# Attention of a head group placed between the projections of the next group, in the last block of a linear-attention layer

**Profile.** One profiled execution on the slowest core, in us unless ns is written; L12 is line 12 of the kernel. 1 busy time (PEld: TensorE's weight loads), 2 busy tenths in 40 slices (PEclk: granted clock), 3 DMA queues, 4 the chain that ended last, 5 costly groups with the idle time before them and its releaser, 6 DMA issues.

```text
span 2930.2 us, 32810 instructions; the slowest of 8 cores (2921.5 to 2930.2 us)
## 1 busy us (share of the span) xinstructions
PE 2630.9 (90%) x12480; PEld 1195.3 (41%) x12480; DVE 819.6 (28%) x1233; ACT 605.8 (21%) x579; POOL 121.4 (4%) x236
## 2 busy tenths in 40 slices
PE   5999969999999999876576999999999999999997
PEld 2444424444444334343232444444444444444443
DVE  1222212222222222358552030212212131211217
ACT  0100000000000000122112413324241413324240
POOL 0110000000000000000000100000000000000000
PEclk9999989999999999978788999999999999999999
DMA  9887982352241122343627833535262443525232
GB/s 153 164 169 180 156 145 80 84 121 92 89 107 59 65 65 51 51 130 79 173 79 164 158 66 72 101 58 101 48 110 44 85 74 72 101 53 101 49 58 115
DMA packets 148871, 287.48 MB, mean 98 GB/s; under 512 B 107376, under 2 KB 107504, under 8 KB 136176
## 3 DMA queue, kind: packets, MB, share of 16 engines
q0 software_dynamic: 32720, 167.92, 33.0%
q1 hardware_dynamic: 116000, 117.46, 14.1%
HBM read 377.75 MB, written 41.94 MB: 143 GB/s over the span
## 4 chain that ended last, share of the span: by engine, by line
PE 81%; DVE 7%; ACT 4%; issue 4%; DMA 3%; another core or an unknown queue 1%; DVEq 0%; SPq 0%; ACTq 0%; POOL 0%; POOLq 0%
PE ps L188 19%; PE ps L211 15%; PE ps L316 14%; PE ps L323 14%; PE ps L341 13%; PE ps L291 2%; ACT t1s L569 2%; DVE k L373 2%; DMA su<-wuT 1%; DMA x<-xT 1%; PE ps L203 1%; PE ps L222 1%; DVE acc L536 1%; PE ps L200 1%
## 5 line engine op out<-in xcount | busy, mean ns | idle before, releaser
L188 PE MATMUL ps<-x,wk 128*128 128x512 bf16 x2560 | 572.8, 383 | 50.8 <-DMA wk<-wkT 23.2
L316 PE MATMUL ps<-xq,rg 128*128 128x512 bf16 x2048 | 468.0, 382 | 18.5 <-ACT rg L623 14.9
L323 PE MATMUL ps<-xq,ru 128*128 128x512 bf16 x2048 | 462.9, 379 | 2.6 <-ACT ru L629 2.6
L341 PE MATMUL ps<-rd,pg 128*128 128x512 bf16 x2048 | 444.5, 379 | 7.6 <-DVE acc L536 5.5
L211 PE MATMUL ps<-wv,x 128*128 128x512 bf16 x2048 | 447.2, 379 | 0.0
L188 PEld LDWEIGHTS ps<-x,wk 128*128 128x128 bf16 x2560 | 248.9, 99 | 353.6 <-issue 65.8
L569 ACT ACTIVATE t1s<-ps,cols 128x512 f32<-128x512 f32 x160 | 109.9, 687 | 1113.1 <-PE ps L200 1108.0
L521 DVE TENSOR_TENSOR pg<-ps,gs 128x512 bf16<-128x512 f32 x128 | 88.5, 692 | 810.4 <-PE ps L323 779.8
L316 PEld LDWEIGHTS ps<-xq,rg 128*128 128x128 bf16 x2048 | 201.5, 98 | 264.5 <-issue 26.2
L341 PEld LDWEIGHTS ps<-rd,pg 128*128 128x128 bf16 x2048 | 199.9, 98 | 250.9 <-issue 10.9
L323 PEld LDWEIGHTS ps<-xq,ru 128*128 128x128 bf16 x2048 | 200.4, 98 | 244.4 <-issue 3.1
(11 more groups left out here) (71 smaller groups left out, 788.4 us busy)
## 6 DMA issues: line engine op xcount, KB each, us to landing
sg<-wgT POOLq DMA_DIRECT2D x64, 512.0 KB, 5.7
su<-wuT POOLq DMA_DIRECT2D x64, 512.0 KB, 5.7
sd<-wdT POOLq DMA_DIRECT2D x32, 1024.0 KB, 9.9
wv<-wv_bf SPq DMA_DIRECT2D x12, 2048.0 KB, 8.7
wk<-wk_bf SPq DMA_DIRECT2D x48, 512.0 KB, 3.3
x<-xT POOLq DMA_DIRECT2D x8, 2048.0 KB, 20.5
wk<-wkT POOLq DMA_DIRECT2D x16, 512.0 KB, 7.8
wv<-wvT POOLq DMA_DIRECT2D x4, 2048.0 KB, 33.9
```

Of the source, the lines that this page charges most:

```text
L188: m = e.matmul(PS[2 * (uu % 2) + half][:, :], wk_v[uu % 4][:, dt, :], xh_v[hf % 3][:, dt, :], start=(dt == 0), stop=(dt == 15))
L316: m = e.matmul(PS[k % 2][:, :], rg_v[rr][:, dt, :], xq_v[:, half * 4:(half + 1) * 4, dt, :], start=(dt == 0), stop=(dt == 15))
L323: m = e.matmul(PS[2 + k % 2][:, :], ru_v[rr][:, dt, :], xq_v[:, half * 4:(half + 1) * 4, dt, :], start=(dt == 0), stop=(dt == 15))
L341: m = e.matmul(PS[4 + c % 4][:, :], pg_v[rg % 2][:, rt, tt * 128:(tt + 1) * 128], rd_v[dslot(rg, os_)][:, rt, :], start=(rt == 0), stop=(r ...
```

**Starting point.**

| what | us |
|---|---|
| time, median of 3 runs | 2925.97 (2925.94 to 2934.89) |
| the profiled execution's own time | 2931.71 |
| its span in the trace (slowest core) | 2930.2 |
| TensorE busy in the span | 2630.9 (90%) |
| VectorE / ScalarE busy | 819.6 / 605.8 |
| 0 to 73: TensorE busy, DMA share | 38.2, 0.98 |
| 73 to 366: TensorE busy, DMA share | 271.3, 0.84 |
| 366 to 440: TensorE busy, DMA share | 48.5, 0.80 |
| 600 to 1300: TensorE busy, DMA share | 628.1, 0.31 |
| 1440 to 1510: TensorE busy, granted clock | 45.8, 0.81 |
| 1650 to 1720: TensorE busy, granted clock | 70.0, 1.00 |
| a half head's activation (L569), product (L373) | 0.687, 0.751 each |
| attention matmuls of 25 quads after 1300 (L253, L268, L270, L278) | 9.4 + 15.7 + 16.2 + 11.4 = 52.7 |

**Task.**

```python
q, k, v = proj(wq), proj(wk), proj(wv)                # per head, 128 wide
q = (q @ fq1_w.T + fq1_b) * (q @ fq2_w.T + fq2_b)
k = (k @ fk1_w.T + fk1_b) * (k @ fk2_w.T + fk2_b)
o = causal_linear_attention(q * dk**-0.5, k, v)       # running state sum of k^T v, masked scores inside a chunk
o = o * rsqrt(mean(o * o) + eps) * norm_w             # per head
x = layernorm(x + o @ wo.T)
xq = activation_quant(rms_norm(x))                    # per token, 8 bits
p = silu(xq @ sign(W_g).T) * (xq @ sign(W_u).T)       # 8192 wide
x = layernorm(x + p @ sign(W_d).T)
```

**Change tried.** The program of every engine is put in a new order, and the buffers follow it.

- The last block projects, for each group of four heads, K, then Q, then V (windows 12 to 15: 16 half heads of K and Q, 8 V tiles). The Q pass after the blocks is gone.
- While group g + 1 is projected, the eight quads of group g run between its half heads and V tiles: after every third step in windows 13 and 14, after every second in window 15. Three quads of the last group run at the end of window 15, five among the first output tiles.
- All projections share three PSUM banks in turn; the feature maps have one bank each, and the maps of a half head come two half heads later, one half at a time. Scores, output and state update have one bank each (before: two). Output tiles have five banks (before: two).
- K2, q2 and v are held for two groups, not for all 16 heads. Quads run over the eight chunks of a group, so each needs the state of the one before it.
- All 32 output tiles come after the projections. The layer norm is cut in two parts on VectorE (`ln_stats`, `ln_quant`), and the second comes after the first output tile of the next token tile.
- The sync queue transposes each group's K in the last block too and each quad's output by itself (32 transposes instead of 8). The copies of the K weights for the next window stay on it, among these transposes.

```diff
 # tensor engine
+            def bank(n):
+                return PS[(n - 1) % 3]
+            def fmap(s_, half):
+                n = fmn(s_, half)
+                ...
+                e.wait_ge(S["pev"], pt["h", s_, half])
+                if n > 1:
+                    e.wait_ge(S["t1"], n - 1)
+                e.matmul(PS[3][:, :], fT[:, f0:f0 + 128], src, start=True, stop=True).then_inc(S["fm"], 1)
+                if n > 1:
+                    e.wait_ge(S["k2"], n - 1)
+                e.matmul(PS[4][:, :], fT[:, f0 + 128:f0 + 256], src, start=True, stop=True).then_inc(S["fm"], 1)
+            def scores(n):
+                g, pr = n // 8, n % 8
+                e.wait_ge(S["k2"], fmn(48 + 8 * g + 7, pr // 4))
+                if n > 0:
+                    e.wait_ge(S["msk"], n)
+                ...
+            def quad(n):
+                ...
+                e.wait_ge(S["pev"], pt["v", 12 + g, pr])
+                e.wait_ge(S["msk"], n + 1)
+                e.wait_ge(S["sbr"], n + 1)
+                if n > 0:
+                    e.wait_ge(S["orm"], n)
+                ...
+                e.wait_ge(S[f"ktT{g % 2}"], ktt(12 + g))
+                if n > 0:
+                    e.wait_ge(S["state"], n)
+                ...
+            def otile(no):
+                ...
+                e.wait_ge(S["pev"], PALL + no - 4 if no >= 5 else PALL)
+                for j in range(16):
+                    m = e.matmul(PS[no % 5][:, :], ofm_v[tt // 4][:, tt % 4, j, :], wo_v[os_][:, j, :],
+                                 start=(j == 0), stop=(j == 15))
+            for w in range(16):
+                hs = heads(w)
+                nh = 2 * len(hs)
+                for j in range(nh + 8):
+                    if j < nh:
+                        head(hs[j // 2], j % 2)
+                    else:
+                        vtile(w, j - nh)
+                    if 2 <= j < nh + 2:
+                        fmap(hs[(j - 2) // 2], j % 2)
+                    if quad_after(w, j) is not None:
+                        quad(quad_after(w, j))
+                    if scores_after(w, j) is not None:
+                        scores(scores_after(w, j))
+                if 1 <= w <= 12:
+                    totals(w - 1)
+            e.wait_ge(S["k2"], 160)
+            for no in range(32):
+                otile(no)
+                n = quad_in_out(no)
+                if n is not None:
+                    quad(n)
+                    if n < 31:
+                        scores(n + 1)
-            for w in range(16):
-                for i in range(4):
-                    head(4 * w + i)
-                    if i > 0:
-                        fmap(4 * w + i - 1)
-                wv_landed(e, w)
-                vtile(w, 0)
-                fmap(4 * w + 3)
-                for tt in range(1, 8):
-                    vtile(w, tt)
-                if 1 <= w <= 12:
-                    totals(w - 1)
-            for uu in range(64, 80):
-                head(uu)
-                if uu > 64:
-                    fmap(uu - 1)
-            fmap(79)
-            smm(0)
-            for n in range(32):
-                if n + 1 < 32:
-                    smm(n + 1)
-                okv(n)
-                if n >= 8 and n % 2 == 1:
-                    k = (n - 8) // 2
-                    otile(k // 4, k % 4)
-            for k in range(12, 32):
-                otile(k // 4, k % 4)
 # vector engine, in a window
+                    if j < nh:
+                        evac(hs[j // 2], j % 2)
+                    else:
+                        vevac(w, j - nh)
+                    n, nn = quad_after(w, j), scores_after(w, j)
+                    if n is not None:
+                        state_add(n)
+                    if nn is not None:
+                        msk(nn)
+                    if n is not None:
+                        red(n)
+                    if 2 <= j < nh + 2:
+                        feat(hs[(j - 2) // 2], j % 2)
+                    if n is not None:
+                        norm(n)
+                    if w == 15 and j == 22:
+                        nw(0)
 # vector engine, output tiles
+            for no in range(32):
+                tt = no // 4
+                oadd(no)
+                n = quad_in_out(no)
+                if n is not None:
+                    state_add(n)
+                    if n < 31:
+                        msk(n + 1)
+                    red(n)
+                if n is not None:
+                    norm(n)
+                if no % 4 == 0 and tt > 0:
+                    ln_quant(tt - 1)
+                if no % 2 == 0 and no <= 12:
+                    nw(no // 2 + 1)
+                if no % 4 == 3:
+                    ln_stats(tt)
+            ln_quant(7)
 # scalar engine
-                else:
-                    e.wait_ge(S["lnd"], 8 * LD)
+                elif n == 1:
+                    e.wait_ge(S["lnd"], 8 * LD)
+                else:
+                    e.wait_ge(S["kvmm"], 32)
                 e.sign(rg_[n % 2][:, :], sg[n % 2][:, :]).then_inc(S["gsg"], 1)
 # sync queue
+            for w in range(16):
+                if w < 12:
+                    for s_ in heads(w + 1)[:4]:
+                        if s_ >= 16:
+                            load_wc(s_)
+                if w == 13:
+                    e.wait_ge(S["pmm"], pt["v", 11, 7])
+                if w == 15:
+                    e.wait_ge(S["wocast"], 64)
+                    e.wait_ge(S["pmm"], pt["v", 14, 7])
+                    load_wo(0)
+                    for n in range(16, 20):
+                        o_tr(n)
+                q0 = 8 * (w - 13)
+                if 13 <= w < 15:
+                    for n in range(q0, q0 + 3):
+                        o_tr(n)
+                k_tr(w)
+                if 13 <= w < 15:
+                    for n in range(q0 + 3, q0 + 5):
+                        o_tr(n)
+                if 12 <= w < 15:
+                    for s_ in heads(w + 1)[:4]:
+                        load_wc(s_)
+                if 13 <= w < 15:
+                    for n in range(q0 + 5, q0 + 8):
+                        o_tr(n)
+                if 4 <= w + 2 < 16:
+                    load_vc(w + 2)
+            for n in range(20, 24):
+                o_tr(n)
+            e.wait_ge(S["pmm"], pt["h", 79, 1])
+            load_wo(1)
+            e.wait_ge(S["pmm"], pt["v", 15, 3])
+            load_wo(2)
+            o_tr(24)
+            o_tr(25)
+            e.wait_ge(S["pmm"], pt["v", 15, 7])
+            load_wo(3)
+            load_xr(0)
+            o_tr(26)
+            load_xr(1)
+            o_tr(27)
+            load_xr(2)
```

More of the change, by code:

```diff
@@ L1 @@
+import collections
 import contextlib
@@ L23 @@
         + [f"kst{i}" for i in range(4)] + [f"vst{i}" for i in range(2)] + ["wocast"]
[L24 to L27, removed]
+        + ["pmm", "pev", "fm", "t1", "k2", "ktT0", "ktT1"] + [f"wo{i}" for i in range(4)]
+        + ["smm", "msk", "sbr", "omm", "kvmm", "state", "sq", "red", "rcp", "srt", "orm", "oT0", "oT1", "ofm"]
+        + ["ust"] + [f"xr{i}" for i in range(4)] + [f"yst{i}" for i in range(4)]
         + ["lnd", "lna", "xqT"]
@@ L69, in build_nc @@
         wk_v = [w[:, :].rearrange("p (d j) -> p d j", j=128) for w in wk]
[L70 to L74, removed]
+        k2 = [at(f"k2_{i}", oB + i * 8 * KB, 4096, BF16) for i in range(2)]
+        k2_v = [k[:, :].rearrange("p (pr h c) -> p pr h c", h=4, c=128) for k in k2]
+        q2 = [at(f"q2_{i}", oB + (2 + i) * 8 * KB, 4096, BF16) for i in range(2)]
+        q2_v = [q[:, :].rearrange("p (pr h c) -> p pr h c", h=4, c=128) for q in q2]
+        v = [at(f"v{i}", oC + i * 8 * KB, 4096, BF16) for i in range(2)]
+        v_v = [t[:, :].rearrange("p (tt j) -> p tt j", j=512) for t in v]
+        ktg = [at(f"ktg{i}", oD + i * 8 * KB, 4096, BF16) for i in range(2)]
         ktg_v = [k[:, :].rearrange("p (pr h d) -> p pr h d", h=4, d=128) for k in ktg]
@@ L79, in build_nc @@
         kqf = [at(f"kqf{i}", oH + i * 2 * KB, T, BF16) for i in range(2)]
-        t1s = [at(f"t1s{i}", oH + 4 * KB + i * 2 * KB, 512, F32) for i in range(2)]
+        t1s = at("t1s", oH + 4 * KB, 512, F32)
         fT = at("fT", oP, 512, BF16)
@@ L126, in build_nc @@
         pg_v = [p[:, :].rearrange("p (rt t) -> p rt t", t=T) for p in pg]
-        rg_ = [at(f"rg{i}", oD + i * 4 * KB, D, BF16) for i in range(2)]
-        ru_ = [at(f"ru{i}", oD + 8 * KB + i * 4 * KB, D, BF16) for i in range(2)]
+        rg_ = [at(f"rg{i}", oD + (1 - i) * 8 * KB, D, BF16) for i in range(2)]
+        ru_ = [at(f"ru{i}", oD + (1 - i) * 8 * KB + 4 * KB, D, BF16) for i in range(2)]
         rg_v = [r[:, :].rearrange("p (d j) -> p d j", j=128) for r in rg_]
@@ L136, in build_nc, with heads, quad_after, scores_after @@
         rd_v = [r[:, :].rearrange("p (rt o) -> p rt o", o=512) for r in rd]
-        vt = {}
+        jobs = [("k", s % H, s // H) for s in range(48)]
+        for g in range(4):
```

(219 more changed lines are left out.)

318 lines of the change are left out of this document (109 added, 209 removed).

**Effect.** Change in run time: -6.4%.

The kernel after takes 2742.24 us (median of 4 runs, 2727.53 to 2761.68), the kernel before 2930.43 us (2925.94 to 2941.19): a ratio of 0.9357, 95% interval 0.9291 to 0.9422, so about 188 us less.

A forecast was written before the change was run, and what follows sets the result against it. TensorE sets the end where the change acts, though not always busy: 2926 - 75 (feature-map waits) - 83 (attention and output stretch) = 2768, said as 2760 us because the output stretch may be shorter; range 2705 to 2820.

The forecast's parts named there:

- The maps: Projections up to 1300 us: TensorE's waits for feature map and product, 62.2 and 30.7 us, vanish; 75 us counted on.
- What the DMA engines take back: First 440 us: DMA engines over 80% busy, so of 93 us of vanishing waits 75 us count; 18 us allowed.
- The attention stretch: From projections' end to feed-forward start, about 1273 to 1571 us: 215 us stand for 298, a gain of 83 us.
- The forecast's price: Attention quads among the projections: an estimate of 1.6 us each, 45 us for 27 quads.
- the 170 us: Output tiles after the projections: 155 us with last five quads, wo wait and slow clock, plus 15 us of tail.
- The way to slower: Last block: single-bank quads and queued K copies open gaps, half of 400 us at clock 0.50; 2960 us, slower 0.04.

**Why the prediction was right.**

The forecast was 2760 us, within 2705 to 2820, from 2926; measured were 2742.24 us. The gain of 188 us has two causes that add up. The first: the feature maps of a head's two halves no longer stand straight behind each other, where TensorE waited for ScalarE and VectorE. With them put back in the changed kernel the time was 2849.7 us, 107 us more. The second: the attention among the projections and the new order of the output stretch. That same kernel, with the old maps, was still 3.0% (some 88 us) faster than the kernel before.

*The maps: right mechanism, term too small.* The forecast counted the idle time at the two waits for the maps (62.2 + 30.7 us), took off 18 us for the DMA engines and booked 75 us. A third row of the same kind, 8.4 us for the product of the Q maps, it left out. A window of four heads fell from 66.8 to 60.5 us, and there are 20 groups of four heads: 126 us. In a steady stretch the rows show 1.27 us of idle time per head (16.5 us for 13 heads), but a head lost 6.3 / 4 = 1.58 us. The rest goes with the pipeline: a matmul of 512 columns takes 0.38 us by itself, while 16 in a row take 3.45 us, 0.216 each; each of a head's two waits lets the pipe run empty and costs the difference of 0.16 us, which the profile books as busy. The Trainium skill (TensorE: Matmul & The Clock Gate, "Single matmul latency" and "Back-to-back issue gap") gives, at full clock, (398 + 512) / 2.4 = 379 ns for one matmul and 512 / 2.4 + 2.5, about 216 ns, from one to the next; the trace agrees with both. The second section also has a sustained figure of about 131 ns for matmuls with their weight loads; the sixteen in a row here take 216 ns each.

*What the DMA engines take back: right sign, not a fixed sum.* The forecast allowed 18 us. In the profiled execution of the changed kernel, its fastest, the wait for copies of the K weights went from 16.4 to 20.9 us up to 22.5 to 34.7 us, some 10 us lost. With the first gate and up loads held back, which changes nothing ahead of the output stretch, the waits in the same place came to anything from nothing to 93 us, core by core. With the maps changed alone in the kernel before it was from nothing to 107.5 us, and the kernel gained only 2.1% by its slowest core. With the maps put back it was 16.8 to 19.0 us, as in the kernel before. There the eight transposes of a K group kept their queue as long (68.05 us on core 7; 71.96 us on core 3 of the changed kernel): what changed is that TensorE gets to the wait earlier. The main thing they stand behind is four background copies of the output weights wo: with these spread out the changed kernel took 2705.9 us, so standing in a row they cost it some 36 us.

*The attention stretch: right.* Before, 295.5 us passed from the end of the projections to the first feed-forward matmul, with the granted clock down to 0.50. The forecast put 215 us in its place: 45 for 27 quads among projections (27 x 1.6 are 43) and 170 for the output tiles with the wait behind them. Measured were about 24 and 174.4, a gain of some 97 us where 83 were forecast. A quad costs 0.89 us rather than 1.6: its 16 short matmuls start 0.06 us behind each other, and a window of the last block with eight quads takes 96.9 us, its projections and maps alone 24 x 3.45 + 16 x 0.43 = 89.7. The forecast's price came from busy rows taken partly at half clock, in which each short matmul counts to its modelled end (0.22 us at full clock). That the 170 us fit so well is partly luck: the output stretch runs faster than forecast, but a stall of the first transpose of quantized rows took about 17 us, and without it the part from the first output tile on took 156 to 158 us.

*The number: partly luck.* The maps gave 126 us where 75 were booked, the stretch 97 where 83 were. Less some 10 us of longer waits for copies and 6 us of feed-forward part, 207 us are to be expected, and in the profiled executions the span of core 7 fell by 213 us. The measured time fell by 188 only, which brought it nearer to the forecast. Likely the slowest core loses more to the copies in the other runs than in the profiled one, but no trace shows it.

*The way to slower did not come.* The forecast feared that quads with single banks and K copies queued behind transposes would open gaps, 2960 us. No gaps open in the last block: between 850 and 1170 us TensorE is busy throughout at clock 1.00 on core 7, and no wait for a K copy or a transpose has a row between 850 and 1190 us. That the K copies stay on the sync queue among the transposes costs nothing there. Nor does moving them help elsewhere: with the K copies moved to ScalarE's queue the kernel took 2761 and 2785 us.

*Where the gain of the stretch comes from.* Not from the quads alone: with two banks for the output tiles and the norm in one piece the output stretch took 209 to 219 us in place of 168 to 179. So about 40 of the 97 us are the cut of the norm and the banks. The other 57 us are left for the attention among projections; that is a difference, no run shows it by itself.

What stays open: the feed-forward part took some 6 us more than before (median of the cores, 1363.1 in place of 1357.1 us), and no run looked at it.

**What to carry to other kernels.**

Where an engine waits for a short chain on two others, put other work of that engine between the links, and price the gain by the period of the loop, not by the idle rows: here the rows held 1.27 of 1.58 us per head. A stage with idle TensorE and half clock is worth more among a busy stage than its own busy time says (32 quads with eleven output tiles took 147.8 us of the old stretch; less 11 x 3.45 for the tiles that is 3.4 us a quad, among the projections it is 0.9). After such a change look at what was timed by the old pace: here background copies had cost some 20 us behind the old pace; behind the new one they cost from nothing to 107 us by the core, and the slowest core sets the time.

**What the runs showed of the hardware.**

Transposes by DMA are slow here while copies that convert float32 to bfloat16 run on the software queue (GpSimd's). Between 400 and 600 us, without wo copies, the eight transposes of a group's K keep the sync queue for 10 to 21 us. While the wo copies ran, in the kernel after (core 3; start us, us, sync-queue entry):

```profile
281.77 23.20 SPq L845 DMA_DIRECT2D wk<-wk_bf x4
314.27 71.96 SPq L860 DMA_TRANSPOSE ktg<-k x8
386.39 0.45 SPq L850 DMA_DIRECT2D wv<-wv_bf x1
```

Later in the same execution, and in the kernel before while its wo copies ran (core 7):

```profile
472.50 10.14 SPq L860 DMA_TRANSPOSE ktg<-k x8
```

```profile
346.26 68.05 SPq L793 DMA_TRANSPOSE ktg<-k x8
```

One such transpose lands in 2.5 us in the median and in 67.4 us at worst in the kernel after, in 63.3 us in the kernel before, in 145.0 us with the maps changed alone. With the maps changed alone, windows of two cores of the same execution, first core 4, then core 2 (us, busy times, PEclk, DMA share, GB/s):

```profile
300.00:350.00 50.00, 36.07 (x158) 15.66 (x156) 9.22 (x13) 2.75 (x4) 0.00 (x0) 0.86 1.18 39
350.00:400.00 50.00, 0.22 (x2) 0.00 (x0) 0.69 (x1) 0.00 (x0) 0.00 (x0) 0.54 0.71 105
```

```profile
300.00:350.00 50.00, 50.00 (x257) 23.66 (x256) 14.13 (x20) 4.04 (x6) 0.00 (x0) 1.00 0.95 209
350.00:400.00 50.00, 50.00 (x257) 23.64 (x256) 14.94 (x21) 4.20 (x7) 0.00 (x0) 1.00 0.44 122
```

The same program on the same chip moves 209 GB/s on one core and 39 GB/s on another, whose engines show as fully busy. On the slow core the packet records have 16 KB packets of the x halves still in flight, 11 of them for over 50 us; on the fast one the last of these ended at 292 us. What decides between the two was not tried, nor whether it is the conversion, the packet size or the queue that slows the transposes. The slowest transpose of quantized rows, 20.6 to 31.3 us over the cores beside the first gate and up loads and 9.8 to 11.8 us with them held back, is a second case of it. Moving the K copies to another queue did not help: on ScalarE's queue the kernel took 2760.9 and 2785.0 us. The Trainium skill (DMA: Bandwidth & Descriptors, "Rules for kernel authors") says the same: queues of several engines run on the same 16 DMA engines and interleave, so spreading transfers over them gains no bandwidth. The measurement agrees as far as it goes.
